# A fusion stage with its turns written out, and VectorE's image sum moved within the turn

**Trace summary.** How to read it: one execution, slowest core, us unless ns; L and a number is a source line. 1 busy time by engine, 2 the same in 40 slices (tenths; PEclk the granted TensorE clock), 3 DMA queues, 4 the chain that set the end, 5 groups by cost and what they waited for, 6 DMA issues and landing times. The chain is left out here.

```text
span 3312.6 us, 86452 instructions
## 1 busy us (share of the span) xinstructions
PE 2903.1 (88%) x30110; PEld 2459.3 (74%) x30111; DVE 1891.7 (57%) x5792; ACT 891.8 (27%) x2390; POOL 1392.8 (42%) x1948
## 2 busy tenths in 40 slices
PE   2688888886999999998999999999996599999998
PEld 1577567753788777777787778777785499999998
DVE  2588678863566666666666666666765333333332
ACT  0456456542222222222222222222221011111111
POOL 6333223311244444444444444444554244444443
PEclk9999899985999999999999999999997799999999
DMA  1000000001111112111111111111111655655563
GB/s 41 13 0 0 1 1 0 0 1 47 38 46 47 46 46 60 46 45 46 46 45 46 46 46 45 46 46 46 59 41 31 233 199 189 190 198 195 191 192 114
DMA packets 122537, 229.07 MB, mean 69 GB/s; under 512 B 44943, under 2 KB 84139, under 8 KB 122120
## 3 DMA queue, kind: packets, MB, share of 16 engines
q1 hardware_dynamic: 73992, 92.42, 9.3%
q10 hardware_dynamic: 22032, 90.25, 8.5%
q0 software_dynamic: 26352, 44.60, 4.0%
HBM read 175.86 MB, written 56.06 MB: 70 GB/s over the span
## 5 line engine op out<-in xcount | busy, mean ns | idle before, releaser
L772 POOL TENSOR_SCALAR f_ob<-f_rt 99x192 f32<-99x192 f32 x192 | 145.6, 768 | 472.8 <-DVE f_rt L1166 472.7
L1386 PE MATMUL m_y<-m_wo,m_hidT 128*128 x1836 | 323.9, 326 | 0.7 <-DVE m_ob L1463 0.7
L848 PE MATMUL f_bank<-f_w_tok,f_patches 128*99 128x192 f32 x1536 | 290.1, 333 | 20.0 <-DMA f_patches<-in_patches 20.0
L1287 POOL DMA_INDIRECT out<-m_ob,m_ids x153 | 158.5, 1036 | 342.5 <-DVE m_ob L1463 334.9
L1386 PEld LDWEIGHTS m_y<-m_wo,m_hidT 128*128 128x128 f32 x1836 | 294.8, 190 | 1.1 <-issue 1.0
L935 PEld LDWEIGHTS f_bank<-f_va,f_at 128*77 128x77 f32 (+2 forms) x3072 | 247.9, 160 | 43.6 <-ACT f_va L816 35.4
L935 PE MATMUL f_bank<-f_va,f_at 128*77 128x65 f32 (+2 forms) x3072 | 256.4, 244 | 17.1 <-ACT f_va L816 17.1
L763 POOL DMA_INDIRECT expert_table<-f_tid_i,f_slot x192 | 193.0, 1005 | 177.4 <-DVE f_slot L1124 117.6
L848 PEld LDWEIGHTS f_bank<-f_w_tok,f_patches 128*99 128x99 f32 x1536 | 239.7, 168 | 20.9 <-issue 20.2
L1451 DVE TENSOR_SCALAR m_hidT<-m_u 128x384 f32<-128x384 f32 x153 | 85.3, 558 | 276.1 <-PE m_u L1375 274.3
L1369 PE MATMUL m_u<-m_xa,m_wi 128*128 128x128 f32 x1836 | 231.1, 276 | 1.5 <-ACT m_xa L1325 1.5
(11 more groups left out here) (230 smaller groups left out, 6807.8 us busy)
## 6 DMA issues: line engine op xcount, KB each, us to landing
m_wi<-in_wi ACTq DMA_DIRECT2D x153, 576.0 KB
f_patches<-in_patches SPq DMA_DIRECT2D x64, 594.0 KB, 4.3
token_rows<-f_rt SPq DMA_DIRECT2D x64, 150.0 KB
token_rows<-f_rt SPq DMA_DIRECT2D x64, 148.5 KB
m_wo<-in_wo SPq DMA_DIRECT2D x1, 9216.0 KB, 25.3
token_rows<-f_rt SPq DMA_DIRECT2D x64, 116.7 KB
out<-f_ob SPq DMA_DIRECT2D x64, 74.2 KB
out<-f_ob SPq DMA_DIRECT2D x64, 73.5 KB
```

The lines of the kernel that those rows point to most:

```text
L772: mm = pool.tensor_scalar(ob[:, q, n, :], rt[:, q, n, 0:D], rt[:, q, n, 2 * D:2 * D + 1], None, ALU.mult)
L848: mm = pe.matmul(B[0][0:CH, n * D:(n + 1) * D], xk[:, p2, k, n * CH:(n + 1) * CH], wt[:, k, :], start=(k == 0), stop=(k == KP - 1))
L1287: pool.indirect_dma_start(out=out.rearrange("b t n -> (b t) n"), out_offset=bass.IndirectOffsetOnAxis(ap=idt[:, p:p + 1], axis=0), in_=ob[ ...
L1386: mm = pe.matmul(ps_y[:, 0:D], hidT[:, par, f, :], wo[:, ds(e, 1), f, :].rearrange("p e n -> p (e n)"), start=(f == 0), stop=(f == FC - 1))
```

**Timings so far.**

| what | value |
|---|---|
| time, median of 3 runs | 3322.16 us |
| profiled execution, its own time | 3314.45 us |
| profiled execution, span | 3312.6 us |
| TensorE matmul busy | 2903.1 us (88%) |
| VectorE busy | 1891.7 us (57%) |
| GpSimd busy | 1392.8 us (42%) |
| ScalarE busy | 891.8 us (27%) |
| mean granted TensorE clock | 0.947 of full speed |

**Reference program.**

```python
h = _L0_tok_ref(x, ...)                                   # patches @ W + b, class token, positions
h = jnp.concatenate([h, _L0_txt_ref(x_txt, ...)], axis=1) # 2 small text layers
h = h + _L0_attn_ref(_layernorm(h), Wq, Wk, Wv, Wo, Wg)   # below
h = h + _L0_ffn_ref(_layernorm(h), ln_w, w_router, wi, wo)

# _L0_attn_ref
q, k = elu(x @ Wq) + 1, elu(x @ Wk) + 1                   # "feature map", 4 heads of 64
v = x @ Wv
out[t] = q[t] @ sum(s<=t) k[s] v[s] / max(q[t] . sum(s<=t) k[s], 1e-6)
return out @ Wo * sigmoid(x @ Wg)

# _L0_ffn_ref: rms norm, router, each token to its best of 16 experts (at most 64 tokens of an item
# for one expert), relu(x @ wi) @ wo, times the router's probability, plus x
```

**Change tried.** All 68 turns are written out with the loop taken away, on TensorE, VectorE, ScalarE and GpSimd; item numbers and semaphore counts are then constants. On VectorE the block under `if a:` (the image sum, its statistics and `var1`) moves from between second statistics and feature map to behind the second half of the masks. The stream of turns of SyncE, which loads patches and stores rows, keeps its own loop.

```diff
         def turns(engine, turn):
-            for i in range(8):
-                turn(i, i % 4, True, i >= 1, i >= 2, i >= 3, i >= 4)
-            with engine.Fori(0, BATCH // 4 - 3) as j:
-                for k in range(4):
-                    turn(4 * j + 8 + k, k, True, True, True, True, True)
-            for i in range(BATCH - 4, BATCH + 4):
-                turn(i, i % 4, i < BATCH, i - 1 < BATCH, i - 2 < BATCH, i - 3 < BATCH, True)
+            for i in range(BATCH + 4):
+                turn(i, i % 4, i < BATCH, 1 <= i <= BATCH, 2 <= i <= BATCH + 1, 3 <= i <= BATCH + 2, i >= 4)
...
@@ GpSimd @@
-            PER = 4
-            for i in range(8):
...
-            with pool.Fori(0, BATCH // 4 - 3) as j:
...
+            turns(pool, turn)
...
@@ VectorE, in turn() @@
                     dve.tensor_scalar(ve2[:], mv2[:, :, 1], LN_EPS, None, ALU.add).then_inc(var2, 1)
-                if a:
...
                 if c:
                     dve.wait_ge(rstd2, i - 2)
...
                 if b2:
                     masks(4)
+                if a:
+
+                    if not isinstance(i, int) or i > 3:
+                        dve.wait_ge(base_ready, i - 3)
+                    dve.wait_ge(tok_done, i + 3)
+                    dve.tensor_tensor(h[:, p4, 0:2, :], B[0][0:CH, 0:2 * D].rearrange("p (c n) -> p c n", c=2), posb[:],
+                                      ALU.add).then_inc(h_ready, 1)
+                    dve.wait_ge(h_ready, i + 2)
+                    dve.wait_ge(text_ready, i + 1)
+                    for n in range(NC_):
+                        mm = dve.bn_stats(out=st1[:, n, :], in_=h[:, p4, n, :])
+                    ch.step(mm)
+                    ch.settle()
+                    carry(dve, passed_dve)
+                    for n in range(NC_):
+                        mm = dve.bn_aggr(out=mv1[:, n, :], in_=st1[:, n, :])
+                    ch.step(mm)
+                    ch.settle()
+                    dve.tensor_scalar(ve1[:], mv1[:, :, 1], LN_EPS, None, ALU.add).then_inc(var1, 1)
                 if d:
...
@@ VectorE, end @@
-            PER = 21
-            for i in range(8):
...
-            with dve.Fori(0, BATCH // 4 - 3) as j:
...
+            turns(dve, turn)
             ch.settle()
```

More of the change, by code:

```diff
@@ L775, in turn @@
                     pool.tensor_tensor(ob[:, q, :, :], ob[:, q, :, :], rt[:, q, :, D:2 * D], ALU.add).then_inc(ob_ready, 1)
-            PER = 4
-            for i in range(8):
-                turn(i, i % 4, True, i >= 1, i >= 2, i >= 3, i >= 4)
-            done = ch.n
-            with pool.Fori(0, BATCH // 4 - 3) as j:
[L781 to L787, removed]
+            turns(pool, turn)
             for q in range(2):
```

**Outcome.** Faster: a run takes 3.6% less time than it did.

The changed kernel takes 3206.28 us (median, 3204.41 to 3206.7) against 3324.61 us for the kernel before beside it: a ratio of 0.9643, 95% interval 0.9626 to 0.966, or 118 us less.

The account below looks back on a forecast made before the run. The prediction took a nearly always busy TensorE to bound the fusion stage, a turn lasting its stream plus short waits. It summed 3322 - 97 (loop) - 10 (moved sum) = 3215 us, range 3192 to 3245 us.

Parts of the forecast that it names:

- Written out, the looped turns take 24.95 us as those of the head do, which saves 97 us.: Fusion stage: 52 looped turns, 26.82 us each, would keep the head's 24.95 us pace once written out, saving 97 us.
- The stalls lie on TensorE's path.: At pass starts VectorE waits for its own issue, 2.14 us, while TensorE waits for masks; whole 97 us counted.
- The moved sum gains 0.17 us a turn, some 10 us.: Masks behind the feature map could start 0.17 us sooner in some 61 turns, about 10 us.
- No cost at the sum's new place.: On VectorE, the sum's new place falls while TensorE works on values and numerators; no cost expected.
- The long code could stall in every turn, 3361 us.: Straight code fetched too slowly: a 2.14 us stall in each of 68 turns, 146 us, about 3361 us; chance of slower 0.04.

**Why the prediction was right in its sum and wrong in its split.**

The change takes 118 us off, 3324.61 to 3206.28 us, by two things of unlike size. With all turns written out and the image sum in its old place the kernel took 3241.81 us against 3317.29 us beside it, 75.5 us less; with the loops kept and only the sum moved it took 3273.92 us, 43.4 us less. The main cause of the larger part is VectorE's jump back at the end of each pass of its loop: 12 times (the first of the 13 passes is entered without a jump) it stood still for 2.1 to 2.5 us before the first and again before a further instruction of the body, 54.3 us in all in the trace, and the changed kernel shows 0.7 us. The main cause of the smaller part is that TensorE no longer waits for the masks, and that with this wait the single turns vanished in which its clock fell to 1.2 GHz.

- "Written out, the looped turns take 24.95 us as those of the head do, which saves 97 us." The pace came out as forecast, 24.83 us and all turns alike, but only with both parts of the change. With the loop alone gone 75.5 us were saved. In the trace before, the 12 turns with a jump back lay 80.9 us above the commonest length (24.93 us) and the turns right behind them 14.4 us, together about the 97 us of the forecast. Written out with the sum in its old place single turns were long all over the stage, 17.9 us over 59 turns: 7.1 in the same two groups, and 10.8 in the others, where it had been 3.4. Straight code in the old order does not hold the pace of the few even turns at the head, and that step failed.
- "The stalls lie on TensorE's path." Right, and VectorE's alone: with only VectorE written out the kernel took 3239.40 us, the same gain; with TensorE, ScalarE and GpSimd written out and VectorE looped it took 3345.52 us, 28 us slower than before. In the first stalled turn TensorE waited 4.87 us for the masks, and its matmuls then ran for a while at the low clock (granted 0.84 over that turn). Over the 12 turns it was 6.7 us a turn, of which some 4.6 were waiting.
- "The moved sum gains 0.17 us a turn, some 10 us." The 0.17 us was exact: looped turns went from 24.93 to 24.76 us. The term is still the one that failed in size, 43.4 us alone and 35 to 43 us on top of the writing out. Left out was that a wait of 0.3 us for the masks, one of four such waits of TensorE in a turn, let its clock fall to 1.2 GHz in single turns, which then took 26.5 to 28 us. Without that wait no turn is long but those with a stall. What shows it is a run that made the masks of the changed kernel 0.29 us late again: 3255.83 us, 49.6 us more, 15 us of it from the longer commonest turn and 30 us from single turns at the low clock. With the loops kept, the move also took 13 us from the 12 stalled turns and all of the 14.4 us from the turns behind them.
- "No cost at the sum's new place." Right for TensorE: the commonest turn is shorter by the full amount, and no new wait of TensorE appeared. On VectorE one small instruction grew from 0.17 to 1.30 us in each turn (the cast of `f_tid_i`), most of the 73 us by which its busy time rose; no wait of TensorE grew with it.
- "The long code could stall in every turn, 3361 us." It did not: VectorE's waits for its own issue over the stage fell to 0.7 us.

So the loop's term was 97 for 75.5 us and the move's 10 for 35 to 43 us, and the errors nearly cancelled. This is not all luck: the 97 us was read as the distance from the looped turns to even ones, and both parts together do make the turns even; that the move was needed for it was not seen. The 9 us that remain come nearly all from the execution that was read: it took 3314.45 us, 3314 - 107 = 3207, and the changed kernel's profiled execution took 3205.91 us, while the sum was taken from a median of 3322.16.

**What to carry to other kernels.**

Compare the length of looped turns with that of written-out ones in the same trace, and look for "issue" waits of 2 us and more at the first instructions of a loop. Here each jump back of VectorE had to bring its body of 448 instructions in again, and writing out that engine's turns alone was enough: with the other three looped the kernel took 3239.40 us, with all four written out 3241.81, and its commonest turn was 0.06 us shorter. VectorE alone written out with the sum moved was not run; by the commonest turns with the sum moved (24.76 us with loops, 24.83 written out) I would put it at 59 x 0.07 = 4 us below the changed kernel, an estimate. Price short waits of a nearly full TensorE by the granted clock as well as by their length: 0.29 us more in each of 61 turns cost 50 us, nearly three times its length. Where turns are even, take the next wait: moving three small pieces of the router's work later gave another 43.5 us.

**What the runs showed of the hardware that was not expected.**

- TensorE was busy for some 95% of every turn (23.76 of 25.00 us), and still its clock fell to half for 3.4 to 6.8 us in single turns of every kernel in which it waited 0.3 us or more for the masks in each turn. Without that wait, and away from the stalls and the stage's end, the clock stayed at 1.00. With a wait of 0.40 us for the masks in every turn it fell in every sixth. A longer wait in one turn did not decide: waits of 0.60 us left the clock alone and one of 0.28 us was followed by a fall.
- Less waiting at one place can cost clock at others: loops shifted by 12 instructions took 25 us from the 12 stalled turns, and the other 47 turns became 30 us longer, so that the time fell by 11 us only (3322.17 to 3311.41).
- VectorE's instructions came in packets of 8.2 KB, 128 instructions each (the queue moved 103 packets, 0.84 MB, with other engines' code among them: 119 with the other three written out), and the same body of 448 instructions was fetched in every pass. Shifting the loop by 12 instructions saved one packet a pass and one of two stalls; shifting it by 128 left both stalls in their places.
- Writing out the loops of the three engines that do not stall made the kernel 28 us slower, again through turns at the lower clock. TensorE's wait for ScalarE's values was 0.35 there instead of 0.26 us; whether this brings the clock down more often is open.
